# Border rows of three node passes stored from ScalarE's queue in place of SyncE's

### What does this kernel compute?

```python
def _gcn_conv(h, W, b, src, dst, norm):
    h = h @ W
    msg = h[src] * norm[:, None]
    out = jax.ops.segment_sum(msg, dst, num_segments=N)
    return out + b

def _L0_gnn_ref(x, edge_index, W1, b1, g1, be1, W2, b2, g2, be2, W3, b3, g3, be3):
    ...
    h = _bn(_gcn_conv(x, W1, b1, src, dst, norm), g1, be1)
    h = _bn(_gcn_conv(h, W2, b2, src, dst, norm), g2, be2)
    h = _bn(_gcn_conv(h, W3, b3, src, dst, norm), g3, be3)
    return h
...
x = _layernorm(x + _L0_gnn_ref(x, edge_index, ...), axis=-1)
x = _layernorm(x + _L1_gnn_ref(x, src, dst, edge_weight, L1_gnn_weight), axis=-1)
```

### What does the change do?

The two border-row stores leave SyncE's program and are begun by ScalarE, right after the scaling activation of the same tile. They read what they read before, go to the same places and count on the same semaphores. SyncE keeps the loads and, in passes 1 and 2, the stores of whole tiles.

```diff
@@ -847,11 +847,6 @@
                     def _(sp):
                         sp.wait_ge(init, 11 if k == 3 else 4)
 
-                        def boundary(u):
-                            sp.wait_ge(t_ready, u + 1)
-                            sp.dma_start(edges[0, u:u + 1, 0:W1], ty[0:1, u % R7, 0, 0:W1]).then_inc(rows_out[u % R7], 16)
-                            sp.dma_start(edges[1, u:u + 1, 0:W1], ty[P - 1:P, u % R7, 0, 0:W1]).then_inc(rows_out[u % R7], 16)
-
                         def store(u):
                             sp.wait_ge(yt_ready, u + 1)
                             sp.wait_ge(side_ready, u + 1)
@@ -862,13 +857,10 @@
                             if u >= R7:
                                 sp.wait_ge(t_ready, u - R7 + 1)
                             sp.dma_start(xd[:, r, 0:F if k == 1 else W1], prev[u]).then_inc(self_in[r], 16)
-                            if u >= 3:
-                                boundary(u - 3)
-                                if k < 3:
-                                    store(u - 3)
-                        for u in range(ET - 3, ET):
-                            boundary(u)
-                            if k < 3:
+                            if k < 3 and u >= 3:
+                                store(u - 3)
+                        if k < 3:
+                            for u in range(ET - 3, ET):
                                 store(u)
                         for r in range(R7):
                             sp.wait_ge(rows_out[r], 32 * n7)
@@ -892,6 +884,8 @@
                                 act.wait_ge(gram_done, u - R7 + 1)
                                 act.wait_ge(stored[r], 16 * (u // R7))
                             nc.scalar.activation(ty[:, r, 1, 0:W1], ty[:, r, 0, 0:W1], ACT.Copy, scale=scale[:, u:u + 1]).then_inc(yt_ready, 1)
+                            act.dma_start(edges[0, u:u + 1, 0:W1], ty[0:1, r, 0, 0:W1]).then_inc(rows_out[r], 16)
+                            act.dma_start(edges[1, u:u + 1, 0:W1], ty[P - 1:P, r, 0, 0:W1]).then_inc(rows_out[r], 16)
                             if u >= 1:
                                 keep(u - 1)
                         keep(ET - 1)
```

### What does the profiler show before the change?

The page is one execution under the profiler, slowest core; times in us unless marked ns, Lnnn a source line. Parts: engine busy times, 40 slices in busy tenths (PEclk is TensorE's granted clock), DMA queues, the critical chain, the costliest instruction groups (busy, mean ns, idle before and its releaser), DMA issues. The chain is left out here.

```text
span 4988.1 us, 78672 instructions
## 1 busy us (share of the span) xinstructions
PE 3773.1 (76%) x17758; PEld 2877.5 (58%) x17758; DVE 2430.8 (49%) x10556; ACT 1917.5 (38%) x5298; POOL 2961.6 (59%) x2962
## 2 busy tenths in 40 slices
PE   3746667724776775666337999888889889999998
PEld 2112256623665654555214777666667678888887
DVE  4957810002444444444435777766667633433433
ACT  0024434411332331222002777677667723333332
POOL 0777767776654556777303777655455456666665
PEclk9988989967998997777657999999999999999999
DMA  3018878824886884554323999899878733333332
GB/s 121 1 24 232 238 229 280 286 89 140 245 243 187 252 239 118 150 145 136 98 83 123 306 297 300 266 280 279 253 224 255 228 104 115 115 112 116 114 114 87
DMA packets 653341, 901.03 MB, mean 181 GB/s; under 512 B 136536, under 2 KB 527341, under 8 KB 653002
## 3 DMA queue, kind: packets, MB, share of 16 engines
q1 hardware_dynamic: 526762, 677.10, 42.7%
q0 software_dynamic: 126272, 220.52, 17.0%
HBM read 595.48 MB, written 348.67 MB: 189 GB/s over the span
## 5 line engine op out<-in xcount | busy, mean ns | idle before, releaser
L1753 PE MATMUL h_pz<-l1w,h_xT 128*128 128x256 f32 x3136 | 723.6, 384 | 1.5 <-issue 1.5
L1052 PE MATMUL a_ps<-a_xs,a_mw 128*128 128x257 f32 x1176 | 449.6, 469 | 314.5 <-DVE a_mw L920 192.7
L1753 PEld LDWEIGHTS h_pz<-l1w,h_xT 128*128 128x128 f32 x3136 | 580.9, 190 | 85.8 <-issue 1.9
L766 PEld LDWEIGHTS a_pg<-a_ty 128*128 128x128 f32 x2352 | 487.7, 210 | 98.9 <-ACT a_ty L894 4.4
L766 PE MATMUL a_pg<-a_ty 128*128 128x260 f32 (+1 forms) x2352 | 538.1, 356 | 3.2 <-ACT a_ty L894 3.2
L829 POOL DMA_INDIRECT a_xs<-l_rows,idx x392 | 396.7, 1012 | 212.1 <-PE a_ps L1052 95.9
L1616 POOL DMA_INDIRECT h_xs<-hop,idxh x392 | 396.1, 1010 | 213.0 <-PE h_ps L1772 134.3
L1052 PEld LDWEIGHTS a_ps<-a_xs,a_mw 128*128 128x128 f32 x1176 | 199.3, 213 | 405.7 <-DVE a_mw L920 266.9
L894 ACT ACTIVATE a_ty<-a_ty,dinv2rep 128x257 f32<-128x257 f32 x392 | 200.2, 511 | 595.8 <-DVE a_ty L931 351.2
L1329 PE MATMUL z_pz<-hmap,z_xT 128*128 128x256 f32 x1568 | 412.6, 386 | 0.0
L1543 PE MATMUL n_pz<-l1w,n_zT 128*128 128x256 f32 x1568 | 406.2, 382 | 0.0
(11 more groups left out here) (434 smaller groups left out, 8473.8 us busy)
## 6 DMA issues: line engine op xcount, KB each, us to landing
l_rows<-g_xm SPq DMA_DIRECT2D x98, 552.0 KB
l_rows<-a_ty SPq DMA_DIRECT2D x392, 138.0 KB
z_hin<-l_rows SPq DMA_DIRECT2D x98, 552.0 KB
a_xd<-l_rows SPq DMA_DIRECT2D x392, 128.5 KB
g_xin<-in_x SPq DMA_DIRECT2D x98, 512.0 KB
z_xin<-in_x SPq DMA_DIRECT2D x98, 512.0 KB
z_rows<-z_o SPq DMA_DIRECT2D x98, 512.0 KB
n_zin<-z_rows SPq DMA_DIRECT2D x392, 128.0 KB
```

Source lines behind the costliest of these rows:

```text
L766: last = pe.matmul(pg[k][:, P * k:XW], t[:, P * k:P * k + P], y[:, P * k:XW], start=False, stop=False)
L1052: pe.matmul(ps[u % RING][:, 0:W1], mw[:, u % RING, :], xs[:, r, 0:W1], start=True, stop=True).then_inc(ps_ready, 1)
L1753: last = pe.matmul(pz[u % 2][:], xT[:, r, c, :], kept_w[c // 2][:, c % 2, :], start=(c == 0), stop=(c == 7))
```

### What were the times without the change?

| what | value |
|---|---|
| time, median of 3 runs | 4990.42 us (4984.73 to 4999.56) |
| profiled execution: time, span | 4989.94 us, 4988.1 us |
| busy PE, DVE, ACT, POOL | 76%, 49%, 38%, 59% |
| activations of the first node pass (L894) | 1181.1 us on |
| activations of the second node pass (L894) | to 1865.3 us |
| activations of the third node pass (L894) | 1903.1 to 2417.3 us |
| pass 1: stretch 1172 to 1534 us | 362 us |
| pass 2: stretch 1534 to 1903 us | 369 us |
| pass 3: stretch 1903 to 2450 us | 547 us |
| ScalarE's scaling activation (L894), its small copy (L885) | 511 ns, 186 ns |

### What was expected?

The prediction took SyncE's issuing to pace passes 1 and 2 at 1.67 us a tile; some 1.55 us after the change saves 0.12 us over 392 tiles, 47 us, giving 4943 us, range 4895 to 4992.

### Did it help?

New time over old: 0.9887, so faster.

The changed kernel takes 4933.36 us in the median (4926.84 to 4942.52, 4 runs) beside 4988.97 us for the kernel before (4 runs). The ratio is 0.9887, with a 95% interval of 0.9864 to 0.991: about 56 us less.

What follows compares the result with a forecast made beforehand.

Steps and rivals of the forecast that it cites:

- SyncE is nearly always issuing: Passes 1 and 2: SyncE's queue round takes 1.52 us plus 0.05 to the next, in a tile of about 1.67 us.
- The late load as what VectorE's sum waits for: Pass 2: when SyncE lags, the own rows' load starts late; VectorE's sum waits 60.8 us, most likely for its landing.
- ScalarE's round of 1.3 to 1.4 us: Passes 1 and 2 after the change: activations of 0.51 and 0.19 us, two issues of about 0.3 us, perhaps gaps; under 1.67.
- A floor of 1.48 us from the DMA engines: Pass 2: DMA engines 0.89 busy, so a tile cannot take less than 0.89 x 1.67 = 1.48 us.
- 1.55 us a tile, a gain of 47 us: Passes 1 and 2: a tile falls from 1.67 to some 1.55 us, 0.12 us over 392 tiles.
- the whole distance: Passes 1 and 2: the tile going all the way to the next limits, not assumed as earlier loads may meet fuller DMA queues.
- Pass 3 does not move: Pass 3: time unchanged, as GpSimd is busy 346.5 of 450 us while SyncE and ScalarE mostly wait.
- The way to the other side, a ScalarE that is held up by the issues: Costlier issues delay ScalarE's next activation: round 1.75 us, 0.08 over today's tile, time about 5022 us; slower given 0.09.

### Why was the prediction right?

The forecast was 4943 us with a range of 4895 to 4992 us and 0.66 for faster; the change made the kernel about 56 us faster, at 4933.36 us. The main cause is SyncE's issue time. In passes 1 and 2 SyncE has to issue a load for every tile, and its four issues a tile, with the short gaps behind them, filled 1.63 of every tile's 1.67 us. Without the two border rows they take 0.99 us, and the tile takes 1.48 us. Putting two issues of the same size back on SyncE, which write zeros to a place that nobody reads, with the border rows left on ScalarE, took the whole gain away (ratio to the kernel before 1.0009, 0.9995 to 1.0023).

Each kernel's trace of pass 2 shows it like this. The second column is the time of the stretch in which SyncE did not stand still, over the tiles. The fourth and fifth follow the chain that leads from one sum on VectorE to the sum four tiles later, in the mean: first the sum, scaling and store of tile u - 4 and whatever SyncE still has to issue ahead of the load of tile u, then that load until it has landed and the sum of tile u starts.

| kernel | SyncE issuing, us a tile | us a tile in pass 2 | sum of u - 4 to load of u, us | load of u to sum of u, us | passes 1 and 2, us |
|---|---|---|---|---|---|
| before | 1.63 | 300 / 180 = 1.67 | 2.61 | 4.08 | 684.2 |
| two spare issues on SyncE, border rows on ScalarE | 1.64 | 300 / 179 = 1.68 | 2.55 | 4.18 | 690.1 |
| both rows by one issue on SyncE | 1.58 | 290 / 180 = 1.61 | 2.35 | 4.13 | 665.6 |
| one row on SyncE, one on ScalarE | 1.30 | 270 / 181 = 1.49 | 1.74 | 4.24 | 618.8 |
| both rows on ScalarE (the change) | 0.99 | 270 / 182 = 1.48 | 1.50 | 4.45 | 618.1 |

In the first three kernels SyncE is the pacer: the tile takes its issuing time and 0.03 to 0.04 us more. At 1.30 us of issuing another limit has taken over, and going down to 0.99 us brings nothing more. The traces show which: a quarter of the chain, (1.50 + 4.45) / 4 = 1.49 us, is the time of a tile. The load of tile u is issued 0.04 us behind the store of tile u - 4, and in 143 of 181 tiles after the change that store starts within 0.1 us of the end of the scaling it waits for. From one row to both, the load leaves 0.24 us earlier and needs 0.21 us longer to land. No run put the next load ahead of the store, so what that would bring is not shown.

- **"SyncE is nearly always issuing" in passes 1 and 2: right.** It stood still for 6.9 of 300 us before and for 90.2 of 270 us after. The Trainium skill says in "DMA: Bandwidth & Descriptors", section "Issuing engines are not separate DMA queues", that starting DMAs from several engines only saves the sequencer's time to start them, which it calls usually small relative to the DMA itself. The traces agree with both: the loads did not land sooner after the change (a median of 3.86 us after their issue ended, 3.48 us before), and a load's issue of 0.43 us is small beside that. But the issues of a tile follow each other in one queue, and the two border rows made up 0.64 us of SyncE's 1.63 us a tile.

- **The late load as what VectorE's sum waits for: right, and for more than was forecast.** The prediction put the 60.8 us in which the sum waited for something unnamed, in 300 us of pass 2, down to the late landing of the own rows' load. In 176 of the 179 tiles of the same 300 us of pass 2 the sum starts within 0.1 us of that landing, so the 112.6 us that the profile puts down to TensorE were mostly waits for it as well; TensorE's product had been ready for a median of 3.55 us. It is the same after the change, in 172 of 181 tiles. The unnamed part by itself measures nothing: it rose to 73.7 us in 270 us while the tiles came faster.

- **ScalarE's round of 1.3 to 1.4 us: too large.** The prediction added two issues of 0.3 us to the two activations. In the trace the issues take 0.20 and 0.26 us and lie beside the activation, which starts with the first of them. ScalarE's activations were busy for 128.75 us over 182 tiles, 0.71 us a tile, and leaving the border rows out altogether gave the same time as having them on ScalarE (4935.21 us, ratio 0.9869 beside 0.9887, intervals that overlap). The Trainium skill describes in "Perfetto Trace Analysis", section "DVE / Act Engine Instruction", that an engine's instruction goes into a wait queue and the sequencer then fetches the next one. This trace agrees as far as it goes: the issue does not wait for the activation to end, both start at 1523.55 us.

- **A floor of 1.48 us from the DMA engines: the number was met by luck.** The prediction took the DMA engines' busy time per tile, 0.89 x 1.67 us, as fixed. It was not: after the change it is 0.94 x 270 us over 182 tiles, 1.39 us. A kernel that loads only half of each tile's own rows, about a sixth less traffic, left the DMA engines 0.87 busy and still took 1.45 us a tile in pass 2. Passes 1 and 2 became 20.6 us shorter by it, where the forecast for a limit in the DMA engines was 39 to 78 us (0.1 to 0.2 us over 392 tiles). What the tiles run into is the chain of the table. The DMA engines' load enters it through the time that a load needs to land.

- **1.55 us a tile, a gain of 47 us: a little small.** The reason for not taking the whole distance, that earlier loads meet a fuller DMA queue, was right: from the start of a load to its tile's sum it became 4.45 us where it had been 4.08, some 0.09 us of every tile. The allowance made for it was mis-sized, against a floor that was none. Pass 2 came down to 1.48 us a tile instead of 1.55, and passes 1 and 2 lost 66.1 us in the profiled execution, of which about 56 us are seen in the timed runs.

- **Pass 3 does not move: right.** From its first to its last scaling activation it took 514.2 us before and 514.7 us after. GpSimd is busy 354.12 of 460 us there as it issues a gather and a scatter for each tile, and SyncE had slack before the change too.

- **The way to the other side, a ScalarE that is held up by the issues: it did not happen,** for the reason given above: the issues lie beside the activation.

### What carries over to other kernels?

Look at an issuing queue as at an engine: issues are not counted as busy time, so a queue that paces a loop shows itself by rounds that follow each other with only short gaps and by how little it stands still. Move issues only until the queue has slack, because here half the move gave the whole gain; and move them to a queue whose engine has a long instruction at that point, beside which they run. Fewer issues are not less issue time by themselves: measure one of the new shape first. Where an instruction waits for several things, the profile can name the wrong one; compare its start with the landing of the load it reads. And once a queue has slack, see what stands ahead of the next load in it: here a store that waits for an older tile, which became part of the next limit.

### What was not expected of the hardware?

- One issue that stored two rows from partitions 0 and 127 took 0.57 us on SyncE (median 568 ns of 588), while two issues of one row each took 0.28 and 0.25 us, and a load of 128 rows about 0.43 us. A load of 64 rows took longer to issue than one of 128, 0.466 us beside 0.424 us in the median of passes 2 and 3. In these rows the bytes of a DMA say little of what its issue costs.
- The first of the two border rows took 0.20 us to issue on ScalarE, beside a running activation (median 201 ns), and 0.28 us on SyncE (median 282 ns). The second took about the same on both, a median of 262 and 254 ns. With the last row alone on ScalarE that one took 201 ns, so the saving goes with being first and not with the row.
- The busy time of the DMA engines per tile fell from 1.48 to 1.39 us when the tiles came faster, with the same traffic per tile. A busy share of 0.89 was no measure of how much faster the tiles could go. What grew instead was the time to landing: a median of 3.48 us after the end of a load's issue at 0.89, and 3.86 us at 0.94.
